# Filling products on TensorE while a mixture-of-experts kernel routes its tokens

## What was changed

A helper issues a number of products of a 128 x 128 matrix of ones with 512 columns of the first weight slot. Their result goes into the fourth bank of the accumulator, where nobody reads it; the next product there starts afresh. Fourteen are put ahead of the slot map's products, eight ahead of the first turn of gathered rows, and three behind it. A wait ahead of the fourteen is on a weight part that was finished during the attention.

```diff
+            def keep_busy(count):
+                for i in range(count):
+                    pe.matmul(ps_s[:, 1], ones16[:], gu[:, 0, 0, 0, 0:512], start=True, stop=True)
+
             pe.wait_ge(const_done, CONST_B)
             pe.wait_ge(route, M_STEP)
...
             pe.matmul(ps_o[:, 0:E], ones16[:], n16[:], start=True, stop=True).then_inc(counts, 1)
 
+            pe.wait_ge(lo_done, 1)
+            keep_busy(14)
             pe.wait_ge(route, HOT_STEP - 1)
             pe.wait_ge(parts, 4)
             for i in range(NI):
...
+            keep_busy(8)
             turn_z(0, 0, 0)
+            keep_busy(3)
             pe.wait_ge(route, E_STEP)
```

## What the kernel has to compute

```python
# B, T, D = 2, 1024, 256; H = 16 heads; context 64; E = 8 experts; I = 704; TOP_K = 2
x = x + xattn(layernorm(x), ctx, ctx, wq, wk, wv, wo, mask)
xf = layernorm(x).reshape(-1, 256)
probs = softmax(xf @ w_router.T)
topw, topi = top_k(probs, 2);  topw = topw / sum(topw)
combine = einsum('tk,tke->te', topw, onehot(topi))
gate = silu(einsum('th,eih->eti', xf, w_gate))
up   = einsum('th,eih->eti', xf, w_up)
down = einsum('eti,ehi->eth', gate * up, w_down)
x = x + einsum('eth,te->th', down, combine)
```

## The kernel as it stood

| what | us |
|---|---|
| median of three executions | 483.83 (483.75 to 484.85) |
| the profiled execution | 485.28 |
| its span, first to last instruction | 483.5 |
| TensorE busy in the span | 389.2 (80%) |
| VectorE busy | 284.0 (59%) |
| ScalarE busy | 224.2 (46%) |
| GpSimd busy | 183.9 (38%) |

### Its profile

How to read it: one execution, slowest core, us unless ns; L and a number is a source line. 1 busy time by engine, 2 the same in 40 slices (tenths; PEclk the granted TensorE clock), 3 DMA queues, 4 the chain that set the end, 5 groups by cost and what they waited for, 6 DMA issues and landing times.

```text
span 483.5 us, 9386 instructions
## 1 busy us (share of the span) xinstructions
PE 389.2 (80%) x2569; PEld 265.4 (55%) x2570; DVE 284.0 (59%) x545; ACT 224.2 (46%) x342; POOL 183.9 (38%) x331
## 2 busy tenths in 40 slices
PE   3679984984964550377999999999999999999980
PEld 2244642642441430255676777777777777777760
DVE  4576873884783669848667555454555445455440
ACT  2346865974874566553544333333333333333320
POOL 3220242033033013583555554444455444455421
PEclk9989996897885755599999999999999999999997
DMA  8992011011011119301112222122122222222300
GB/s 293 427 426 91 0 45 43 0 45 43 1 44 43 44 49 405 123 24 25 32 34 45 39 37 41 25 42 43 34 42 34 37 38 38 43 43 27 43 4 0
DMA packets 17157, 34.99 MB, mean 72 GB/s; under 512 B 2832, under 2 KB 13328, under 8 KB 16112
## 3 DMA queue, kind: packets, MB, share of 16 engines
q1 hardware_dynamic: 9216, 24.74, 13.1%
q0 software_dynamic: 7488, 9.32, 12.0%
q10 hardware_dynamic: 432, 0.66, 0.4%
HBM read 26.31 MB, written 9.31 MB: 74 GB/s over the span
## 4 chain that ended last, share of the span: by engine, by line
PE 67%; DVE 12%; POOL 7%; issue 6%; ACT 4%; DMA 1%; ACTq 0%; POOLq 0%; DVEq 0%
PE psum L1348 28%; PE psum L1359 6%; PE psum L1184 5%; PE psum L1371 5%; PE psum L1373 4%; PE psum L1372 4%; DVE mx L851 2%; POOL newton L373 2%; PE psum L1212 2%; PE psum L1375 2%; PE psum L1333 2%; PE psum L1169 1%; DVE region_a L855 1%; DVE gu L898 1%; PE psum L1250 1%
## 5 line engine op out<-in xcount | busy, mean ns | idle before, releaser
L1348 PE MATMUL psum<-gu,region_b 128*128 x936 | 147.3, 314 | 1.2 <-DVE region_b L943 1.2
L1348 PEld LDWEIGHTS psum<-gu,region_b 128*128 128x128 f16 x936 | 92.0, 98 | 47.0 <-issue 1.8
L548 POOL DMA_INDIRECT out<-region_b,s_cur x39 | 62.4, 1601 | 108.8 <-DVE region_b L1077 65.5
L1063 DVE SCALAR_TENSOR_TENSOR region_b<-psum,uinv_tile,region_b 128x352 f32<-128x352 f32 x78 | 44.8, 583 | 39.6 <-PE psum L1348 35.3
L791 ACT ACTIVATE region_b<-psum 128x768 f16<-128x768 f32 x39 | 31.5, 808 | 78.1 <-PE psum L1359 78.1
L1083 DVE TENSOR_TENSOR region_b<-psum,region_b 128x640 f16<-128x640 f32 x39 | 32.2, 825 | 46.9 <-ACT region_b L791 46.9
L1371 PE MATMUL psum<-region_a,region_b 128*128 x195 | 53.2, 273 | 5.6 <-issue 3.3
L531 POOL DMA_INDIRECT region_b<-z_rows,g_cur x39 | 42.2, 1083 | 33.9 <-POOL g_cur L528 32.7
L1373 PE MATMUL psum<-region_a,region_b 128*128 x195 | 53.2, 273 | 0.0
L1372 PE MATMUL psum<-region_a,region_b 128*128 x195 | 53.1, 273 | 0.0
L783 ACT ACTIVATE region_b<-psum,inv_tile 128x352 f32<-128x352 f32 x78 | 42.4, 554 | 16.8 <-PE psum L1348 16.8
(11 more groups left out here) (200 smaller groups left out, 628.6 us busy)
## 6 DMA issues: line engine op xcount, KB each, us to landing
gu<-in_w_gu SPq DMA_DIRECT2D x8, 1408.0 KB, 19.8
region_a<-in_w_dn SPq DMA_DIRECT2D x8, 768.0 KB, 10.3
region_b<-in_x SPq DMA_DIRECT2D x4, 512.0 KB, 6.9
out<-region_b SPq DMA_DIRECT2D x4, 512.0 KB, 2.9
z_rows<-z_s SPq DMA_DIRECT2D x4, 512.0 KB, 2.9
region_b<-z_rows,g_cur POOLq DMA_INDIRECT x39, 2.9
out<-region_b,s_cur POOLq DMA_INDIRECT x39, 3.8
region_a<-in_wk ACTq DMA_DIRECT2D x1, 256.0 KB, 3.1
```

The source lines that it names most:

```text
L548: pool.indirect_dma_start(out=out, out_offset=bass.IndirectOffsetOnAxis(ap=s_cur[:, s:s + 1], axis=0), in_=y_out[:, s], in_offset=None, bo ...
L1063: last = dve.scalar_tensor_tensor(hid[:, c * CW:(c + 1) * CW], pg[:, 2 + c, 0:CW], uinv_tile[:, bass.ds(t, 1)], gate[:, c * CW:(c + 1) * C ...
L1348: last = pe.matmul(pg[:, c, 0:CW], z[:, k], gu[:, bass.ds(e, 1), part, k, c * CW:(c + 1) * CW] .rearrange("p o n -> p (o n)"), start=(k == ...
```

## Forecast, written ahead of the run

The prediction took a chain over VectorE, GpSimd and one DMA gather, not the matrix engine, to bound the kernel around the change. Its terms summed to minus 0.2 to 0 us, giving 483.7 us, range 482.9 to 485.2.

## Timing with the edit

New time over old: 1.0042, so close to no change.

The changed kernel takes 486.53 us (median of 6, 485.92 to 487.42) against 484.77 us for the kernel before (median of 6, 483.75 to 485.17): a ratio of 1.0042, 95% interval 1.0027 to 1.0058. The ratio follows the means, which lie 2.0 us apart; by the medians 1.8 us are lost. No change was forecast. Single executions of either kernel scatter by more than a microsecond, so the two profiled spans (484.3 and 483.5 us) are compared stage by stage, not as wholes.

What follows compares the result with a forecast made beforehand.

Steps and rivals of the forecast that it cites:

- The sizes on TensorE: Added products: fourteen at most 6.3 us within 9.24 us idle; eight delay first turn 0.8 to 2.5; three fit 1.24 us.
- The gain: First gate-and-up group: 1.3 us (5.05 against 3.74 us) removed by the filling, but eaten up by the later first turn.
- the gain of 0.2 us there: Slot map's products: shrink by perhaps 0.2 us if the raised clock lasts until then, inherited by the whole chain.
- The step that failed: After first gate-and-up group: ends between 208 and 210.5, weight map waits for GpSimd until 211.74, so no gain or loss.
- The way to slower: Late turn pushes VectorE's scale steps into GpSimd's two multiplications, stretching these some 2 us: 485.8 us; slower by over 0.3%: 0.11.

## Review

### Why the forecast of no change was wrong

The main cause of the loss is a collision: the eight filling products delay the first turn of gathered rows, VectorE's scale steps behind it fall beside GpSimd's two multiplications of 2.3 us, and two steps of 0.17 us last 2.28 and 2.02 us. The first hidden values are turned 17.6 us after the slot map instead of 16.25, which is 1.3 us of the loss; the profiled executions put another 1.1 us in the last tile. Two runs show it from both sides: with all the filling and VectorE's scale steps moved ahead of the turned rows the kernel took 485.01 us against 485.00 before, and with no filling, but the same steps made late, 486.70 us.

- **The sizes on TensorE were right.** The fourteen products ahead of the slot map were to take at most 6.3 us in an idle gap: they took 5.08 us. The eight ahead of the first turn were to delay it by 0.8 to 2.5 us: it came 2.1 us later, counted from the slot map (7.54 against 5.47 us).
- **The gain was rightly put at nothing.** The first gate-and-up group fell from 5.05 to 3.78 us, but its end is not what the second tile waits for. With the collision avoided and that group at 3.75 us, the kernel was still level with the kernel before.
- **The clock did not last until the slot map.** The fourteen raised it, but TensorE idled from 188.7 to 193.0 us and the level was back at 0.50 in the windows behind 192 us; the slot map's products took 0.73 us as before, so the gain of 0.2 us there that was held possible didn't come.
- **The step that failed** was "the weight map still waits for GpSimd until 211.74, so neither gain nor loss arrives". In its sum, the forecast followed the late turn only into the products of TensorE. Behind the weight map stands the turn of the hidden values, which also needs a scale from VectorE, and VectorE does its scale steps behind the turned rows, in order. The slack of these steps was the 0.77 us between the end of the last of these steps with two inputs (206.29) and GpSimd's start (207.06), not the 3.85 us that VectorE idled afterwards, because each step that overlaps waited for the end of a multiplication. The turn came 2.1 us later, well beyond that slack.
- **The way to slower was named with the wrong victim.** The forecast's strongest way to slower was that the late turn pushes VectorE's scale steps into GpSimd's two multiplications; as worded, the multiplications then stretch by 2 us, giving 485.8 us, and slower by over 0.3% had a chance of 0.11. The meeting came, but the multiplications stayed at 2.33 and 2.34 us and VectorE stood still instead. That its 2.0 us lie near the measured 1.8 is partly luck: the collision itself made 1.3 us, and the last tile, which the forecast didn't have, the rest.
- **The starting point was low.** The forecast of 483.7 us was counted from 483.83 us, the median of three executions; beside the changed kernel the kernel before took 484.77 us. So of the 2.8 us between the forecast and 486.53 us, 0.9 are no effect of the change.
- **The last tile was not in the sum.** In all four profiled executions that had the collision and nothing added in the last tile, the clock fell within the last down products, which then took 3.0 to 3.3 us; in the three without the collision they took 2.17 us. Filling the idle time ahead of them brought the changed kernel from 486.62 to 485.83 us, with overlapping intervals. With the collision avoided, the fall went too. Why a kernel that is 1.3 us late loses the clock there after the same idle time of 2.23 us, the runs don't show.

What stays open: with the eight products alone the median was 485.31 us, 0.3 us above before, though the one profiled execution, at 486.47 us one of the two slowest of twelve, had the collision. Without the eight the loss was gone (485.00 us), so they are needed for it; how the fourteen and the three add to it isn't settled.

### What to carry to other kernels

Filling an idle engine is not free when the work behind it feeds another engine in order: follow the delay through every queue that it reaches, and compare it with the time until a step would run beside something that stops it, not with the idle time that a row of the profile gives. Ask first whether the products that would run faster end a wait at all. When a small vector step must be done before a long GpSimd operation on the same memory, put it ahead of anything that can come late; here moving one call took the whole loss away.

### What the runs showed of the hardware

- **A VectorE step with two inputs waits out a GpSimd multiplication, however small the step.** Steps on 8 columns, 0.17 us alone, lasted 2.0 to 2.3 us beside a GpSimd multiplication of 2.33 us and ended 0.02 to 0.03 us behind it; a step on 320 columns, 0.49 us alone, lasted 2.59 us. In the gap between two such multiplications one waiting step got through, and the next waited for the second. The reciprocal, with one input, took 0.20 us beside the multiplication as it did alone. The Trainium skill states this rule on its page "SBUF — State Buffer", section "Who interferes with whom": a vector instruction with two inputs in SBUF contends with a GpSimd instruction that reads SBUF, one with at most one such input does not (outside VectorE's two-port modes), and the one that starts second is blocked until the other has finished. The traces agree: 2.28 and 2.02 us with two inputs, 0.20 us with one.
- **It works the other way round as well.** GpSimd's copy of one index column lasted 2.37 us beside VectorE's 3.15 us split of a weight half in the kernel before; the copy ahead of that split took 0.19 us.
- **The same stall stands ahead of the slot map, in the kernel before already and on its critical chain.** Of VectorE's two equal one-hot products the second took 4.30 us instead of 2.29, and GpSimd's multiplication 4.37 us, where two of its size took 2.33 and 2.34 us later. GpSimd started behind the first product's start and ended 2.2 us behind its end; the second product started during GpSimd's multiplication and ended 2.1 us behind it. The slot map's second half starts 0.06 us after that. All eight profiled executions have this row at 4.31 us in the chain. What another order would gain is an estimate of up to 2.0 us (4.30 less 2.29); no run tried it.

```profile
189.96 2.29 DVE L1023 TENSOR_TENSOR xn<-iota,row 128x2048 f16<-128x2048 f16 x1
190.08 4.37 POOL L512 TENSOR_TENSOR rinv_w<-zt,tok 128x1280 f16<-128x1280 f16 x1 [3.86 <-DVE zt L1020]
192.29 4.30 DVE L1023 TENSOR_TENSOR o_raw<-iota,row 128x2048 f16<-128x2048 f16 x1
```

- **After the filling, a raised clock did not outlast an idle stretch of 4.3 us** (188.7 to 193.0 us), nor did every idle stretch of 2.23 us ahead of the last tile's products leave it alone: in four profiled executions it fell during the products that followed, in three it did not. Even one kernel differed from execution to execution: behind the first group of the changed kernel the clock stayed up after 1.77 us of idleness in one execution (1.00 from 211 to 215 us) and fell after 1.98 us in another (0.71 from 211 to 213 us, then 0.50).
